# A two-layer quantised feed-forward kernel: the mixed rows turned by DMA transpose instead of on TensorE

### What does this kernel compute?

```python
w = weights[conditions]
y = jnp.einsum('bct,bcd->bdt', x, w)

def _act_quant(x):
    scale = 127.0 / jnp.clip(jnp.max(jnp.abs(x), axis=-1, keepdims=True), EPS)
    return jnp.clip(jnp.round(x * scale), -128.0, 127.0) / scale

def _weight_quant(w):
    scale = 1.0 / jnp.clip(jnp.mean(jnp.abs(w)), EPS)
    return jnp.clip(jnp.round(w * scale), -1.0, 1.0) / scale

def _bitlinear(x, w):
    ...
    return jnp.einsum('bsd,hd->bsh', xq, wq)

h = jax.nn.gelu(_bitlinear(y, w1))      # w1: 1024 x 256
out = x + _bitlinear(h, w2)             # w2: 256 x 1024
```

### What was edited?

Pairs 0 to 2 are turned as before. From pair 3 on ScalarE rounds the pair to 16-bit whole numbers (`y_int`), SyncE issues a DMA transpose from SBUF to SBUF (`y_turned`), and VectorE copies that to `y_t`. SyncE issues it ahead of the store that follows. In VectorE's step of an even tile the copy, the pair's maximum and the pair's scales now all stand ahead of the tile's maximum. The PSUM bank that `yt_ps` held becomes a second buffer for the output of `down`.

```diff
             def store(pair):
-                sp.wait_ge(result_ready, 2 * pair + 2)
+                sp.wait_ge(o_free, 2 * pair + 2 + len(o_of))
...
+            def turn_pair(pair, n):
+                sp.wait_ge(y_int_ready, pair + 1 - TURNED)
+                sp.wait_ge(y_int_ready, pair + 1 - TURNED)
+                sp.sem_inc(turn_issued, 1)
+                sp.dma_start_transpose(y_turned[:, n, :].rearrange("p (c q) -> p c q", q=P),
+                                       y_int[:, n, :]).then_inc(y_turned_in, 16)
...
                     quad = 2 * i + parity
+                    turn_pair(2 * quad, 0)
                     store(2 * quad - 4)
                     sp.wait_ge(x_in, 16 * quad + 32)
                     load_x(QUAD * (quad + 2), QUAD).then_inc(x_in, 16)
+                    turn_pair(2 * quad + 1, 1)
                     store(2 * quad - 3)
                     sp.wait_ge(y_ready, 2 * quad + 2)
                     load_mix(quad + 2, parity)
...
+        o_of = [o_ps, yt_ps[:, :].bitcast(F32)]
...
-                sums = o_ps
+                sums = o_of[k % 2]
                 if isinstance(s, int) and s >= TILES - len(last_sums):
                     sums = last_sums[s - TILES]
-                elif not isinstance(s, int) or s >= 1:
-                    pe.wait_ge(result_ready, s)
+                else:
+                    pe.wait_ge(o_free, s + 1)
...
-            def stage1(quad, parity, n):
-
-                turn_pair(2 * quad + n - 1, (n - 1) % 2)
-                mix_pair(quad, parity, n)
...
                 if stage1_n is not None:
-                    stage1(i + 1, parity, stage1_n)
+                    mix_pair(i + 1, parity, stage1_n)
                 turn(s - 2, (k - 2) % RING)
...
             def copy_pair(pair, n):
...
+                else:
+                    dve.wait_ge(y_turned_in, 16 * (pair + 1 - TURNED))
+                    nc.vector.tensor_copy(y_t[:, n, :], y_turned[:, n, :]).then_inc(y_t_ready, 1)
...
                     result(s - 4, k)
-                tile_max(s, k)
                 copy_pair(pair - 1, 1 - n)
                 pair_max(pair, n)
-                tile_step(s, k)
+                pair_h_scale(1 - n)
                 pair_step(pair, n)
-                tile_o_scale(s, k)
                 pair_inv(pair, n)
-                pair_h_scale(1 - n)
-                tile_inv(s, k)
+                tile_max(s, k)
+                tile_scales(s, k)
...
             def round_pair(pair, n):
                 act.wait_ge(y_inv_ready, pair + 1)
-                if not isinstance(pair, int) or pair >= 2:
+                if not isinstance(pair, int) or pair >= TURNED:
+                    for e in range(2):
+                        ins = nc.scalar.activation(y_int[:, n, e * D:(e + 1) * D], y_ps[:, e * D:(e + 1) * D],
+                                                   ACT.Copy, scale=y_inv[:, 2 * n + e:2 * n + e + 1])
+                    ins.then_inc(y_int_ready, 1)
+                    return
+                if pair >= 2:
```

More of the change, by code:

```diff
@@ L31 @@
 BF16 = mybir.dt.bfloat16
+I16 = mybir.dt.int16
 I32 = mybir.dt.int32
@@ L58, in adaln_ffn @@
     RING = 4
+    TURNED = 3
     WARM_UP = 4, 9, 2, 2
@@ L116, in adaln_ffn @@
         y_mag = sb("y_mag", [P, 2, 2 * D], F32)
+        y_int = sb("y_int", [P, 2, 2 * D], I16)
+        y_turned = sb("y_turned", [P, 2, 2 * D], I16)
         y_t = sb("y_t", [P, 2, 2 * D], BF16)
@@ L167, in adaln_ffn @@
         yt_ps_ready = sem("yt_ps_ready")
+        y_int_ready = sem("y_int_ready")
+        y_turned_in = sem("y_turned_in")
+        turn_issued = sem("turn_issued")
         y_t_ready = sem("y_t_ready")
@@ L177, in adaln_ffn @@
         o_ready = sem("o_ready")
-        result_ready = sem("result_ready")
+        o_free = sem("o_free")
         last_rounded, last_turned = sem("last_rounded"), sem("last_turned")
@@ L268, in _ @@
             sp.wait_ge(y_ready, 4)
+            turn_pair(3, 1)
             load_mix(3, 1)
@@ L278, in _ @@
                     load_mix(quad + 2, parity)
-            with sp.Fori(2 * (QUADS - 4), TILES // 2 - 1) as pair:
+            for quad in range(QUADS - 2, QUADS):
+                for n in range(2):
+                    turn_pair(2 * quad + n, n)
+                    store(2 * quad - 4 + n)
+            for pair in range(TILES // 2 - 4, TILES // 2 - 1):
                 store(pair)
             for tile in (TILES - 2, TILES - 1):
-                sp.wait_ge(result_ready, tile + 1)
+                sp.wait_ge(o_free, tile + 1 + len(o_of))
                 sp.dma_start(out_rows[:, tile:tile + 1, :], x_tiles[:, tile:tile + 1, :]).then_inc(stored, 16)
@@ L350, in turn_pair @@
                 pe.wait_ge(y_mag_ready, pair + 1)
-                if not isinstance(pair, int) or pair >= 1:
+                if pair >= 1:
                     pe.wait_ge(y_t_ready, pair)
@@ L375, in mix_pair @@
                     pe.wait_ge(mix_in[parity], 8 * SPT * (quad + parity))
-                if not isinstance(pair, int) or pair >= 1:
+                if not isinstance(pair, int) or pair > TURNED:
+                    pe.wait_ge(y_int_ready, pair - TURNED)
+                elif pair >= 1:
                     pe.wait_ge(y_mag_ready, pair)
@@ L404, in turn @@
                 if isinstance(s, int) and s == TILES - 2:
-                    turned = yt_ps
+                    turned = o_ps[:, :].bitcast(F16)
+                    pe.wait_ge(o_free, TILES - 5 + len(o_of))
                 else:
@@ L515, in _ @@
                         step(2 * i + 1 + parity, k, k // 2 if k % 2 == 0 else None, parity)
-            turn_pair(2 * QUADS - 1, 1)
             for k in range(QUAD):
@@ L558, in copy_pair @@
             def copy_pair(pair, n):
-                dve.wait_ge(yt_ps_ready, pair + 1)
-                nc.vector.tensor_scalar(y_t[:, n, :], yt_ps[:, 0:2 * D], -HALF_OFFSET, None,
-                                        ALU.add).then_inc(y_t_ready, 1)
+                if isinstance(pair, int) and pair < TURNED:
+                    dve.wait_ge(yt_ps_ready, pair + 1)
+                    nc.vector.tensor_scalar(y_t[:, n, :], yt_ps[:, 0:2 * D], -HALF_OFFSET, None,
+                                            ALU.add).then_inc(y_t_ready, 1)
+                else:
+                    dve.wait_ge(y_turned_in, 16 * (pair + 1 - TURNED))
+                    nc.vector.tensor_copy(y_t[:, n, :], y_turned[:, n, :]).then_inc(y_t_ready, 1)
             def tile_max(s, k):
@@ L594, in result @@
                 dve.wait_ge(o_scale_done, s + 1)
-                sums = last_sums[s - TILES] if isinstance(s, int) and s >= TILES - len(last_sums) else o_ps
+                sums = last_sums[s - TILES] if isinstance(s, int) and s >= TILES - len(last_sums) else o_of[k % 2]
                 row = x_all[:, bass.ds(s * D, D)]
                 nc.vector.scalar_tensor_tensor(row, sums[:, 0:D], o_scale_of(s, k), row,
-                                               ALU.mult, ALU.add).then_inc(result_ready, 1)
+                                               ALU.mult, ALU.add).then_inc(o_free, 1)
             def weight_mean(total, mean):
@@ L636, in stage1_step @@
                     result(s - 4, k)
-                tile_max(s, k)
                 copy_pair(pair - 1, 1 - n)
                 pair_max(pair, n)
-                tile_step(s, k)
+                pair_h_scale(1 - n)
                 pair_step(pair, n)
-                tile_o_scale(s, k)
                 pair_inv(pair, n)
-                pair_h_scale(1 - n)
-                tile_inv(s, k)
+                tile_max(s, k)
+                tile_scales(s, k)
             w_half = HK // 2 * D
+            dve.sem_inc(o_free, len(o_of))
             for place in (zeros, *mix):
@@ L761, in copy_turned @@
                 act.wait_ge(gt_ps_ready, s + 1)
-                turned = yt_ps if isinstance(s, int) and s == TILES - 2 else gt_ps
+                turned = o_ps[:, :].bitcast(F16) if isinstance(s, int) and s == TILES - 2 else gt_ps
                 nc.scalar.activation(g_t[:, k, :], turned[:, :], ACT.Copy, bias=-HALF_OFFSET).then_inc(g_t_ready, 1)
```

### What does the profiler show before the change?

The page is one execution under the profiler, slowest core; times in us unless marked ns, Lnnn a source line. Parts: engine busy times, 40 slices in busy tenths (PEclk is TensorE's granted clock), DMA queues, the critical chain, the costliest instruction groups (busy, mean ns, idle before and its releaser), DMA issues.

```text
span 110.5 us, 2768 instructions
## 1 busy us (share of the span) xinstructions
PE 98.6 (89%) x811; PEld 71.5 (65%) x825; DVE 93.7 (85%) x270; ACT 83.6 (76%) x112; POOL 45.8 (41%) x56
## 2 busy tenths in 40 slices
PE   5995595929999999999999999999999997999980
PEld 1444263717668787878787878787878775677760
DVE  5167978598798989898989898989898989998881
ACT  4027978757988979796979697969796979799800
POOL 6577507432616252525353434343434343444400
PEclk9999999999999999999999999999999999999998
DMA  1897586356005430633062407230202020302035
GB/s 5 298 297 246 160 310 202 77 153 205 13 0 145 149 112 7 148 136 111 11 213 72 116 3 189 96 113 6 95 0 95 0 95 0 101 0 98 0 97 194
DMA packets 14660, 12.06 MB, mean 109 GB/s; under 512 B 4596, under 2 KB 13908, under 8 KB 14652
## 3 DMA queue, kind: packets, MB, share of 16 engines
q1 hardware_dynamic: 14172, 11.34, 33.8%
q0 software_dynamic: 336, 0.62, 1.9%
q10 hardware_dynamic: 144, 0.00, 0.1%
HBM read 7.34 MB, written 4.62 MB: 108 GB/s over the span
## 4 chain that ended last, share of the span: by engine, by line
PE 73%; DVE 7%; DMA 7%; ACT 4%; issue 4%; SPq 1%; ACTq 0%
PE h_ps L392 21%; PE o_ps L429 21%; PE y_ps L381 14%; PE gt_ps L413 11%; DMA w_in<-in_w 7%; PE yt_ps L355 4%; ACT y_mag L747 2%; DVE g_max L566 2%; DVE y_max L542 2%; PE h_ps L429 2%; ACT g L756 1%; ACT w_t L782 1%; DVE g_mag L730 1%; DVE w_low L609 1%; DVE x_all L597 0%
## 5 line engine op out<-in xcount | busy, mean ns | idle before, releaser
L333 POOL TENSOR_SCALAR g_mag<-g,g_inv 128x1024 f32<-128x1024 f32 x31 | 34.7, 1119 | 49.3 <-DVE g_inv L584 49.3
L566 DVE TENSOR_REDUCE g_max<-g 128x1 f32<-128x1024 f32 x32 | 38.8, 1212 | 2.7 <-ACT g L756 2.5
L763 ACT ACTIVATE g_t<-gt_ps 128x1024 bf16<-128x1024 f16 x30 | 30.8, 1028 | 9.4 <-PE gt_ps L413 9.4
L756 ACT ACTIVATE g<-h_ps,h_scale 128x1024 f32<-128x1024 f32 x32 | 35.9, 1121 | 2.3 <-PE h_ps L392 2.3
L392 PE MATMUL h_ps<-w_t,y_t 128*128 128x512 bf16 x114 | 31.0, 379 | 1.3 <-ACT w_t L782 0.6
L429 PE MATMUL o_ps<-w_t,g_t 128*128 128x256 bf16 x224 | 29.0, 273 | 0.1
L429 PEld LDWEIGHTS o_ps<-w_t,g_t 128*128 128x128 bf16 x224 | 21.8, 98 | 8.8 <-issue 0.5
L413 PE MATMUL gt_ps<-ident,g_mag 128*128 128x128 f16 x248 | 18.9, 220 | 0.2 <-DVE g_mag L730 0.2
L381 PE MATMUL y_ps<-x_all,mix 128*128 (+1 forms) x64 | 17.3, 393 | 1.2 <-ACT mix L777 1.2
L413 PEld LDWEIGHTS gt_ps<-ident,g_mag 128*128 128x128 f16 x248 | 16.4, 98 | 2.9 <-DVE g_mag L730 0.5
L392 PEld LDWEIGHTS h_ps<-w_t,y_t 128*128 128x128 bf16 x128 | 11.2, 98 | 8.5 <-ACT w_t L782 0.8
(11 more groups left out here) (71 smaller groups left out, 61.4 us busy)
## 6 DMA issues: line engine op xcount, KB each, us to landing
out<-x_all SPq DMA_DIRECT2D x15, 256.0 KB, 2.2
x_all<-in_x SPq DMA_DIRECT2D x7, 512.0 KB, 3.9
w_in<-in_w SPq DMA_DIRECT2D x2, 512.0 KB, 4.6
w_in<-in_w SPq DMA_DIRECT2D x4, 256.0 KB, 3.3
x_all<-in_x SPq DMA_DIRECT2D x2, 256.0 KB, 4.9
mix_dram<-mix_samples SPq DMA_DIRECT2D x1, 384.0 KB, 2.9
mix<-mix_dram SPq DMA_DIRECT2D x24, 16.0 KB, 1.8
out<-x_all SPq DMA_DIRECT2D x2, 128.0 KB, 1.9
```

What stands on the lines that cost most here:

```text
L333: nc.gpsimd.tensor_scalar(g_mag[:, k, :], g[:, k, :], g_inv[:, k:k + 1], MAGIC, ALU.mult, ALU.add).then_inc(g_mag_ready, 1)
L566: nc.vector.tensor_reduce(g_max[:, k:k + 1], g[:, k, :], AX.X, ALU.max, apply_absolute_value=True).then_inc(g_max_done, 1)
L756: nc.scalar.activation(g[:, k, :], h_ps[k % 2][:, :], ACT.Gelu_apprx_tanh, scale=h_scale[:, k:k + 1]).then_inc(g_ready, 1)
L763: nc.scalar.activation(g_t[:, k, :], turned[:, :], ACT.Copy, bias=-HALF_OFFSET).then_inc(g_t_ready, 1)
```

### How fast was the old version?

| what | before |
|---|---|
| time, median of 3 runs | 112.76 us (112.0 to 113.07) |
| the profiled execution: its own time | 112.24 us |
| the profiled execution: its span | 110.5 us |
| TensorE matmul busy | 98.6 us, 89% |
| VectorE busy | 93.7 us, 85% |
| ScalarE busy | 83.6 us, 76% |
| GpSimd busy | 45.8 us, 41% |
| chain that ended last: TensorE, VectorE, DMA, ScalarE | 73%, 7%, 7%, 4% |
| chain: `turn_pair` on TensorE (L355) | 4% |
| L566, maximum of a tile, VectorE | x32, mean 1212 ns |
| L542, maximum of a pair, VectorE | x16, mean 683 ns |
| L561, copy of a turned pair, VectorE | x16, mean 417 ns |
| L333, rounding of a tile, GpSimd | x31, mean 1119 ns |

### Faster or slower?

Run time went up by 5.7%.

The changed kernel took 119.27 us (median of 4 runs, 119.01 to 120.22) where the kernel before took 112.91 us (112.0 to 113.33): the ratio is 1.057, with a 95% interval of 1.051 to 1.064. It is 6.4 us slower. The chip has a slower state, in which the core's clock shows lower in a run's records, and the ratios in this text are of runs outside it, so that a ratio can differ a little from the quotient of two medians.

What follows compares the result with a forecast made beforehand. TensorE bounds the middle; 13 turns of 0.27 us off it give at most 3.5 us (109.3 us). Stalled pairs give back a third, leaving 13 times 0.17, 2.2 us less: 110.6 us, range 108.6 to 117 us.

Steps and rivals of the forecast that it cites:

- TensorE bounds the middle: Middle of the kernel: TensorE nearly always busy, one pair following the other every 5.51 us.
- each of the 13 turns taken off it is worth 0.27 us: Pairs 3 to 15 on TensorE: each turn holds it 0.27 us, so at most 3.5 us saved, 109.3 us.
- 2.7 us from the rounded pair to a copy that can start: DMA transpose of a pair: estimated from a store's 2.2 us, since a transpose should cost more.
- a stall of about 1 us: VectorE, free at 67.73, waits for the transpose of the pair rounded at 66.01, until 68.7.
- VectorE's copy may get shorter: VectorE's copy of a turned pair: possibly shorter than before, put at 0.3 us in the path.
- the sum of 4.3 us: From 68.7 to 73.0: copy 0.3, pair's maximum 0.7, its scales 0.4, tile's maximum and step 1.4, GpSimd 1.5.
- It just fits: Path through VectorE and GpSimd ends at 73.0, before TensorE turns that tile at 73.4 or about 73.1.
- VectorE had little room: Middle of the kernel: VectorE, busy about nine tenths, has little room to spare.
- The rival, a transpose of 4 us: Slow issue or traffic: path about 1 us late, pairs about 0.5 us longer, 118 us; slower by over 1%: 0.33.

### Why was the prediction wrong?

The forecast was 110.6 us, 2.2 us faster; measured was 119.27 us against 112.91 us, 6.4 us slower. The kernels named below as variants were timed beside kernels before of 113.2 to 113.5 us.

**The main cause.** VectorE's new copy of a turned pair, from SBUF to SBUF, cannot run while GpSimd rounds a tile. In the new order it starts about 0.37 us after such a rounding of 1.12 us, pair after pair, and stands still until the rounding is over: 13 casts took 10.6 us where they take 0.283 us each, 3.7 us, when GpSimd is idle. These 6.9 us fell on VectorE, which had no idle time left. It became the engine that sets the pace, and a pair took 6.05 us instead of 5.51. With the cast left out (so that later pairs keep old contents) the kernel took 111.0 us; with the same copy done by a form that doesn't stand still (a maximum over one element each), though 0.68 us long, 117.0 us; with one line moved, so that the tile's maximum lies between the start of the rounding and the cast, 109.9 us, each cast taking 0.28 us. The Trainium skill, "SBUF — State Buffer", section "Who interferes with whom", says that VectorE in its two-port modes and GpSimd share a pair of SBUF ports as an exclusive lock: who comes first holds it for a whole instruction. This case agrees: a cast that began 0.15 us before a rounding ran unhindered in 0.29 us, while a cast made longer (1.31 us) and begun first stretched the rounding from 1.12 to 2.04 us. A copy from PSUM at the same place took its usual 0.41 us.

**TensorE bounds the middle, and each of the 13 turns taken off it is worth 0.27 us, 3.5 us in all.** Right for the kernel before, and for the saving as long as VectorE keeps up. With VectorE's old order kept and the pairs turned by DMA the kernel took 109.1 us, 3.3 us below the kernel before on the same chip by the ratio of 0.971 (0.957 to 0.984) and 4.1 us by the medians, and a pair 5.25 us, which is 5.51 less 0.26. The bound of 3.5 us lies inside that interval; the second output buffer is in this gain too and was not tried alone. For the changed kernel the step was wrong: TensorE no longer bounds it, and waits 9.1 us in all for GpSimd.

**2.7 us from the rounded pair to a copy that can start, and a stall of about 1 us for it.** The latency was right: issue 0.11 us after the rounding, landing 2.5 us later. The stall was not there. VectorE came to the cast at 66.70 when the transpose had landed at about 66.1. VectorE was late by then, but this is not all of it: with the cast left out VectorE came on time, in pairs of mostly 5.2 us, and still waited for only 2 of the 13 transposes, 1.0 us in all. The forecast set the time of a rounded pair in the old order (66.01) against the time of the copy in the new one (67.73). The change moves the pair's maximum ahead of the tile's maximum as well, so the pair is rounded and its transpose issued earlier too; the transpose issued at 65.58 landed by about 68.1, and VectorE was there at 68.42.

**"VectorE's copy may get shorter", and 0.3 us for it in the sum of 4.3 us from the copy to the end of GpSimd's rounding.** This is the step that failed. It took 0.82 us until the next operation began, not 0.3. The sum came to 4.73 us (66.70 to the end of the rounding at 71.43), and TensorE's turn began at 71.49, right behind it. The other terms were near their sizes.

The forecast also held this term against the wrong limit. It asked only whether that path still reaches TensorE's turn in time ("It just fits"), and with the stall of 1 us it had allowed 5.3 us for it, more than the 4.73 measured. It did not add up VectorE's own work for a pair, though it had said that VectorE had little room. In the changed kernel that work fills the pair: 5.23 us for everything but the cast, and 0.82 us for the cast, 6.05 us in all. With a short cast, which held VectorE for 0.20 us where the old order was kept, it would be 5.43 us, an estimate from these rows, and the gain on 5.51 us about 1 us for 13 pairs, half of the forecast.

What was missed is in the profile before. GpSimd is busy 41% of the time, its rounding starts right after the odd tile's inverse scale, and the new order puts the copy just one short operation later: the rounding starts at 67.27, and VectorE would be free for the copy at 67.73. Near its end the kernel before even shows such a standstill once, of a scale operation that takes 0.21 us elsewhere:

```profile
67.27 1.12 POOL L333 TENSOR_SCALAR g_mag<-g,g_inv 128x1024 f32<-128x1024 f32 x1 [0.80 <-DVE g_inv L584]
...
94.81 1.12 POOL L333 TENSOR_SCALAR g_mag<-g,g_inv 128x1024 f32<-128x1024 f32 x1 [0.78 <-DVE g_inv L584]
...
95.00 0.96 DVE L555 TENSOR_SCALAR h_scale<-y_max,w_unit 128x2 f32<-128x2 f32 x1
```

**The rival, a transpose of 4 us, with 118 us.** It had a time close to the measured one and the wrong cause, so its closeness is luck. The transposes took 2.5 us, and about 8 us of the 119.3 went with the cast while all transposes stayed.

**The new order.** The prediction gave it no cost of its own. Alone on the kernel before it took 114.64 us against 113.17 (ratio 1.018, 1.003 to 1.034), 1.5 us by the medians and 2.1 by the ratio, uncertain within that interval. It took up the idle time that VectorE had, 3.0 us between 40 and 90 us, and a pair grew from 5.48 to 5.6 us on average. In the changed kernel the two costs can be told apart as an estimate from the rows: of the 0.80 us by which a pair is longer than the 5.25 us of the old order, 0.62 is the standstill (0.82 instead of 0.20 us for the cast) and the other 0.18 the order.

### What carries over to other kernels?

Before VectorE's copy is moved from PSUM to SBUF, look at what GpSimd does at that moment: here a copy that takes 0.28 us alone cost 0.8 to 0.9 us for being started 0.4 us into a GpSimd operation, and the same copy placed behind one more VectorE operation (the tile's maximum, 1.22 us) cost nothing extra. A group's mean duration that is far from its minimum (815 ns against 294 ns), with an idle time of zero, is how such a standstill looks in a profile. A path that still fits is not enough: add up, for each pair, all the work of every engine that is nearly full. Taking work off the bounding engine pays only if the engine behind it, here VectorE at about nine tenths, keeps its length.

### What did the runs show of the hardware?

- The same values copied in another order, with a stride of 128 elements, take 1.31 us instead of 0.28 us (one cast, begun 0.16 us before a rounding), and are still held up by GpSimd (1.96 us for a cast that starts 0.32 us into a rounding). The Trainium skill, "VectorE: DVE Perf Modes", section "What auto-detection actually checks", makes the two-port mode depend on an even outermost dimension and on both tensors lying in SBUF, and the strided form meets both; the trace agrees that the lock stays.
- A maximum over one element each, int16 to bf16, takes 0.67 to 0.69 us for 512 elements in all 13 cases, 12 of them begun during a rounding on GpSimd; a plain cast takes 0.28 us. The slower form is the better one next to a busy GpSimd where the copy can't be moved.
- The standstill is not a matter of size: a scale operation on 128x2 numbers from SBUF to SBUF took 0.70 to 1.30 us instead of 0.21 when it began during a rounding, and ended with it, once each in six of the eight kernels, the kernel before among them. The tile's maximum (1.21 us, SBUF), the pair's maximum (0.68 us, PSUM), the addition of a result from PSUM into SBUF (0.48 us) and the copy from PSUM (0.41 us) kept their lengths when they began during a rounding.
- A DMA transpose of 128x512 16-bit elements from SBUF to SBUF holds SyncE's queue for 1.20 us, where a plain store holds it for 0.4 us, and lands 2.5 us after its issue, with at most 0.1 us of spread in the changed kernel, beside stores and loads. In two of the faster variants one transpose held the queue for 2.1 us, and the slowest landed 3.3 us after its issue.
